# A decoder layer whose delta-rule stage is cut in three, with the last part of one batch beside the first part of the next

### Which function is being tuned?

```python
q, k, v = (silu(short_conv(x @ W)) for W in (Wq, Wk, Wv))        # taps over 4 tokens
beta = sigmoid(x @ Wb)
q, k = l2norm(q), l2norm(k)
A = inverse(I + strict_lower(beta * k @ k.T))                     # by chunks
u, w = A @ (beta * v), A @ (beta * k)
delta = q @ S + incl_lower(q @ k.T) @ (u - w @ S); S = S + k.T @ (u - w @ S)
ms = mix(concat(conv3(v), conv15(v), conv31(v))) @ channel_mixer
gate = [x, mean|ms|, mean|delta|, mean|v|]
wts = softmax(gelu(gate @ fusion_w1 + fusion_b1) @ fusion_w2 + fusion_b2)
o = rmsnorm(wts0 * ms + wts1 * delta + wts2 * v) @ Wo
x1 = layernorm(x + o)
```

### What does the change do?

Stage A becomes A1 (sums, norms and the first 8 steps of the inverse), A2 (the other 12 steps and the states) and L (mixing, gate, norm). A run now holds A2 and L of batch i+1 and A1 of batch i+2: A2 has slots 0 to 15 of 38, and L and A1 share slots 16 to 37. L gets a bank ring and tiles of its own (one bank, shared with F), and A keeps two banks. The taps are cut too: 70 of the 98 stand beside A1 of their batch, 28 beside A2. Segments of B, R and F get new slots; the projections hold one tile instead of three. The products of constants ahead of four steps of the inverse (8 + 5 + 5 + 5 a batch) go, the others stay. ScalarE copies v for the gate, one copy a batch.

```diff
@@ -53,8 +53,8 @@
 F_USES = ["k_proj", "v_proj", "q_proj"]
 A_USES = (["sums", "k_tok", "v_tok", "k_chan"]
           + [f"{s}{c}" for s in INVERSE for c in range(NC)]
-          + ["u0", "wT1", "S0", "o0", "u1", "o1"]
-          + ["mix", "ms", "statT", "hid0", "hid1", "logit", "oT", "attn"])
+          + ["u0", "wT1", "S0", "o0", "u1", "o1"])
+L_USES = ["mix", "ms", "statT", "hid0", "hid1", "logit", "oT", "attn"]
...
-LATE = ["u0", "S0", "u1", "o1", "mix", "ms", "statT", "hid", "logit", "fuse", "gate", "rms", "oT",
-        "attn", "norm"]
+HEAD = INVERSE.index("W")
 SEGMENTS = dict(
-    A=["sums", "k_tok", "k_chan"] + INVERSE + LATE,
+    A2=INVERSE[HEAD:] + ["u0", "S0", "u1", "o1"],
+    L=["mix", "ms", "statT", "hid", "logit", "fuse", "gate", "rms", "oT", "attn", "norm"],
+    A1=["sums", "k_tok", "k_chan"] + INVERSE[:HEAD],
...
-TAPS_AT = [3, 3, 3, 5, 3, 4, 4, 4, 4, 3, 4, 4, 5, 2, 4, 9, 4, 4, 4, 6, 2, 4, 0, 3, 4, 4]
-SEGMENTS["T"] = list(range(len(TAPS_AT)))
-LAST = len(SEGMENTS["A"])
+TAPS_HERE = [2, 2, 3, 2, 2, 2, 2, 2, 2, 2, 3, 2, 2]
+TAPS_NEXT = [3] * 14 + [4] * 7
+SEGMENTS["T2"], SEGMENTS["T1"] = list(range(len(TAPS_HERE))), list(range(len(TAPS_NEXT)))
+LAST = 38
 
 BESIDE = dict(
-    A=range(LAST), T=range(len(TAPS_AT)),
-    B=[0, 1, 2, 4, 6, 7, 8, 9, 10, 12, 12, 13, 14, 16, 17, 18, 19, 20, 21, 25, 26, 27, 27, 27,
-       28, 30, 32, 33, 34, 34, 35],
-    R=[2, 3, 4, 4, 6, 6, 6, 8, 9, 10, 11, 12, 13, 15, 17],
-    F=[22, 23, 25, 25, 26, 26, 28, 28, 29],
+    A2=range(16),
+    L=[16, 17, 20, 21, 24, 26, 28, 30, 32, 34, 36],
+    A1=[18, 19, 22, 23, 25, 27, 29, 31, 33, 35, 37],
+    T2=range(13), T1=range(17, 38),
+    B=[0, 1, 2, 3, 4, 5, 6, 8, 8, 9, 10, 11, 11, 13, 13, 14, 15, 16, 17, 19, 20, 21, 23, 24, 25,
+       27, 28, 29, 31, 32, 33],
+    R=[1, 2, 3, 3, 4, 5, 5, 7, 8, 9, 10, 11, 12, 13, 14],
+    F=[4, 5, 6, 7, 8, 13, 13, 14, 16],
...
-        F = bank_ring(ctx, nc, "F", F_USES, psum[3:4])
-        A = bank_ring(ctx, nc, "A", A_USES, psum[0:3])
+        F = bank_ring(ctx, nc, "F", F_USES, psum[2:3])
+        L = bank_ring(ctx, nc, "L", L_USES, psum[2:3])
+        A = bank_ring(ctx, nc, "A", A_USES, psum[0:2])
         R = bank_ring(ctx, nc, "R", R_USES, psum[3:4])
...
-        pre = sb("pre", [P, 3, 2, 3 + T])
-        y = sb("y", [P, 3, 2, T])
-        th = sb("th", [P, 3, 2, T])
+        pre = sb("pre", [P, 2, 3 + T])
+        y = sb("y", [P, 2, T])
+        th = sb("th", [P, 2, 2, T])
...
-        y1 = W[0][0][:, :, :].rearrange("p (a h) t -> p a (h t)", a=2)
-        ms = W[0][2][:, :, :].rearrange("p (a h) t -> p a (h t)", a=2)
+        late = [sb(f"late{n}", [P, 2, T]) for n in range(2)]
+        y1 = late[0]
+        ms = sb("ms", [P, 2, T])
...
-                if not (isinstance(i, int) and i < 3):
-                    wait_read(R, pe, i - 3, "pos")
+                if not (isinstance(i, int) and i < 2):
+                    wait_read(L, pe, i - 2, "attn")
...
+            def stage_a1(i):
+                yield "sums"
+
+                bank = take(A, pe, i, "sums")
+                stream(A, i, "sums", 4)
...
-                waits = {"gramT": 8, "T8T": 5, "T32T": 5, "TT": 5}
-                for name in INVERSE:
...
+                steps = inverse_steps(i)
+                for name in INVERSE[:HEAD]:
                     yield name
-                    if name in waits:
-                        stream(A, i, f"{name}0", waits[name])
                     for c in range(NC):
                         steps[name](c)
 
+            def stage_a2(i):
...
+            def stage_l(i):
                 yield "mix"
                 if isinstance(i, int) and i == 0:
                     pe.wait_ge(consts_in, CONSTS)
 
                 pe.wait_ge(sem["taps"], total("taps", i, PER["taps"]))
-                bank = take(A, pe, i, "mix")
+                if not (isinstance(i, int) and i + 1 >= B):
+                    wait_read(F, pe, i + 1, "q_proj")
...
-                if not (isinstance(i, int) and i + 2 >= B):
-                    wait_read(F, pe, i + 2, "q_proj")
...
-            run(A=stage_a(0), F=stage_f(1))
-            run(A=stage_a(1), B=stage_b(0), F=stage_f(2))
-            run(A=stage_a(2), B=stage_b(1), R=stage_r(0), F=stage_f(3))
+            run(A1=stage_a1(0))
+            run(A2=stage_a2(0), F=stage_f(1), L=stage_l(0), A1=stage_a1(1))
+            run(A2=stage_a2(1), B=stage_b(0), F=stage_f(2), L=stage_l(1),
+                A1=stage_a1(2))
+            run(A2=stage_a2(2), B=stage_b(1), R=stage_r(0), F=stage_f(3), L=stage_l(2),
+                A1=stage_a1(3))
             with pe.Fori(2, B - 2) as i:
-                run(A=stage_a(i + 1), B=stage_b(i), R=stage_r(i - 1), F=stage_f(i + 2))
-            run(A=stage_a(B - 1), B=stage_b(B - 2), R=stage_r(B - 3))
+                run(A2=stage_a2(i + 1), B=stage_b(i), R=stage_r(i - 1), F=stage_f(i + 2),
+                    L=stage_l(i + 1), A1=stage_a1(i + 2))
+            run(A2=stage_a2(B - 1), B=stage_b(B - 2), R=stage_r(B - 3), L=stage_l(B - 1))
...
+            def stage_l(i):
-                read_out(A, i, "mix", y1[:, :, :], halves)
+                act.activation(vg[:, :, :], vt[:, :, :], ACT.Copy)
+                read_out(L, i, "mix", y1[:, :, :], halves)
                 yield "ms"
...
-            def taps(i):
-
-                begin(i, ("taps",))
-                for n in range(len(TAPS_AT)):
+            def taps(i, counts, first):
+
+                for n in range(len(counts)):
                     yield n
-                    for tap, scale, hf in TAP_ORDER[given["taps"]:given["taps"] + TAPS_AT[n]]:
+                    if n == 0:
+                        begin(i, ("taps",))
+                        given["taps"] = first
+                    if first == 0 and n == 0 and not (isinstance(i, int) and i == 0):
+                        wait_filled(L, dve, i - 1, "mix")
+                    for tap, scale, hf in TAP_ORDER[given["taps"]:given["taps"] + counts[n]]:
...
+            def taps_next(i):
+                return taps(i, TAPS_NEXT, 0)
+
+            def taps_here(i):
+                yield from taps(i, TAPS_HERE, sum(TAPS_NEXT))
                 end(("taps",))
```

More of the change, by code:

```diff
@@ L100 @@
 )
[L102 to L104 removed]
+TAPS_HERE = [2, 2, 3, 2, 2, 2, 2, 2, 2, 2, 3, 2, 2]
+TAPS_NEXT = [3] * 14 + [4] * 7
+SEGMENTS["T2"], SEGMENTS["T1"] = list(range(len(TAPS_HERE))), list(range(len(TAPS_NEXT)))
+LAST = 38
 BESIDE = dict(
[L107 to L111 removed]
+    A2=range(16),
[6 more added lines that the diff above has]
+    F=[4, 5, 6, 7, 8, 13, 13, 14, 16],
 )
 def order(names):
[L117 removed]
+    return [(name, segment) for n in range(LAST)
+            for name in ("A2", "L", "A1", "B", "R", "F", "T2", "T1") if name in names
             for at, segment in zip(BESIDE[name], SEGMENTS[name]) if at == n]
@@ L269, in decoder_layer @@
         vt = sb("vt", [P, NC, D])
+        vg = sb("v_gate", [P, NC, D])
         vb = sb("vb", [P, NC, D])
@@ L286, in decoder_layer @@
         acc = sb("acc", [P, 3, 2, T])
-        y1 = W[0][0][:, :, :].rearrange("p (a h) t -> p a (h t)", a=2)
-        ms = W[0][2][:, :, :].rearrange("p (a h) t -> p a (h t)", a=2)
+        late = [sb(f"late{n}", [P, 2, T]) for n in range(2)]
+        y1 = late[0]
+        ms = sb("ms", [P, 2, T])
         st = sb("st", [P, NC, 3 * H])
         gst = sb("gst", [P, T])
-        hdn = [W[n][1][:, :, :].rearrange("p (a h) t -> p a (h t)", a=2) for n in range(2)]
+        hdn = late
         lg = sb("lg", [P, NC * H, 3])
@@ L296, in decoder_layer @@
         wts = sb("wts", [P, NC * H, 3])
-        o1 = W[1][2][:, :, :].rearrange("p (a h) t -> p a (h t)", a=2)
+        o1 = late[1]
         o2 = sb("o2", [P, NC, D])
@@ L301, in decoder_layer @@
         rrms = sb("rrms", [P, NC * H])
-        oT = W[1][0][:, :, :].rearrange("p (a h) t -> p a (h t)", a=2)
+        oT = late[0]
         bns = sb("bns", [P, NC, 6])
@@ L634, in stage_f, with inverse_steps @@
                 chan_product(F, i, "q_proj", wqkv_sb[:, 0, :, :], xT_sb)
[L636 to L659, removed]
+            def inverse_steps(i):
                 def chunk(c):
@@ L711, in stage_a @@
                                                   [f"T32T{c}"])
-                waits = {"gramT": 8, "T8T": 5, "T32T": 5, "TT": 5}
-                for name in INVERSE:
-                    yield name
-                    if name in waits:
-                        stream(A, i, f"{name}0", waits[name])
+                return steps
+            def stage_a1(i):
+                yield "sums"
+                bank = take(A, pe, i, "sums")
+                stream(A, i, "sums", 4)
+                pe.wait_ge(sem["sq"], total("sq", i, 2))
+                for c in range(NC):
+                    for t in range(2):
+                        for hf in range(2):
+                            at = c * 8 + t * 4 + hf * 2
+                            mm(wide(bank, at, 2), sq[:, t, hf, c * P:(c + 1) * P],
+                               widened(headsel_sb[:, :]))
```

(137 more changed lines are left out.)

59 lines of the change are left out of this document (22 added, 37 removed).

### Where does the old version spend its time?

One profiled execution on the slowest core, in us unless ns is written; L12 is line 12 of the kernel. 1 busy time (PEld: TensorE's weight loads), 2 busy tenths in 40 slices (PEclk: granted clock), 3 DMA queues, 4 the chain that ended last, 5 costly groups with the idle time before them and its releaser, 6 DMA issues. The chain is left out here.

```text
span 1598.2 us, 25750 instructions
## 1 busy us (share of the span) xinstructions
PE 1284.7 (80%) x9008; PEld 1039.2 (65%) x9008; DVE 1055.2 (66%) x2387; ACT 737.7 (46%) x1185; POOL 397.5 (25%) x303
## 2 busy tenths in 40 slices
PE   4886898688879778887888798788765299999992
PEld 3674776576567557755765675576443189999992
DVE  4976865895689378748856893785343256776764
ACT  1321765476365636554653556366467033333320
POOL 4203103331322241133113222411112112322223
PEclk8998999899899989998999899899777599999996
DMA  7100000000100000000001000000200114444314
GB/s 301 45 1 24 5 1 21 8 22 1 28 8 15 8 22 11 11 22 9 22 1 28 9 15 2 21 9 14 105 11 13 49 22 104 125 138 108 96 21 125
DMA packets 37827, 64.07 MB, mean 40 GB/s; under 512 B 8573, under 2 KB 27494, under 8 KB 34762
## 3 DMA queue, kind: packets, MB, share of 16 engines
q1 hardware_dynamic: 28250, 44.75, 8.5%
q0 software_dynamic: 9456, 17.71, 5.1%
HBM read 39.36 MB, written 22.09 MB: 38 GB/s over the span
## 5 line engine op out<-in xcount | busy, mean ns | idle before, releaser
L1285 DVE SCALAR_TENSOR_TENSOR acc<-vpad,msw,acc 128x256 f32<-128x256 f32 x736 | 326.9, 513 | 5.1
L1000 ACT ACTIVATE nhat<-bank 120x512 f32<-120x512 f32 x320 | 174.0, 601 | 68.6 <-PE bank L557 67.9
L557 PE MATMUL bank<-ixp,sel 97*120 97x256 bf16 x640 | 116.1, 298 | 62.5 <-ACT nhat L1000 49.3
L1107 ACT ACTIVATE nhat<-nhat 120x2048 f32<-120x2048 f32 x80 | 153.5, 1919 | 4.4
L557 PE MATMUL bank<-masks 128*128 128x512 bf16 x496 | 133.8, 409 | 23.0 <-DVE o L1392 15.0
L1000 ACT ACTIVATE W<-bank 128x512 f32<-128x512 f32 x168 | 95.7, 598 | 106.6 <-PE bank L557 61.4
L1783 POOL TENSOR_TENSOR prod<-gs,Qs 128x512 f32<-128x512 f32 x40 | 52.4, 1310 | 369.7 <-ACT gs L1000 248.4
L557 PE MATMUL bank<-w_part,hT_part 128*128 128x256 f32 x1152 | 140.1, 284 | 0.0
L557 PEld LDWEIGHTS bank<-w_part,hT_part 128*128 128x128 f32 x1152 | 138.7, 192 | 0.0
L557 PE MATMUL bank<-xeT_part,w_part 128*128 128x512 f32 (+1 forms) x768 | 137.2, 340 | 1.5 <-DVE xeT_part L1595 1.5
L557 PEld LDWEIGHTS bank<-ixp,sel 97*120 97x120 bf16 x640 | 74.9, 143 | 92.1 <-ACT nhat L1000 71.3
(11 more groups left out here) (257 smaller groups left out, 2540.2 us busy)
## 6 DMA issues: line engine op xcount, KB each, us to landing
w<-in_w SPq DMA_DIRECT2D x16, 1024.0 KB, 9.4
expert_in<-gs POOLq DMA_DIRECT2D x6, 1056.0 KB, 13.1
xe<-expert_in SPq DMA_DIRECT2D x8, 792.0 KB, 6.3
xT<-in_xT SPq DMA_DIRECT2D x8, 256.0 KB, 2.8
xT_fusion<-in_xT SPq DMA_DIRECT2D x8, 256.0 KB, 2.6
x_tok<-in_x_tok SPq DMA_DIRECT2D x8, 256.0 KB, 2.6
y_rows<-x SPq DMA_DIRECT2D x8, 256.0 KB, 3.6
fx<-y_rows SPq DMA_DIRECT2D x8, 256.0 KB, 5.1
```

The source lines that it names most:

```text
L557: return nc.tensor.matmul(o, lhsT, rhs, start=first, stop=last)
L1000: nc.scalar.activation(dst, view(bank), func, **kw).then_inc(was_read(ring, use), 1)
L1107: act.activation(nhat[half][:, :, :], nhat[half][:, :, :], ACT.Relu, scale=-1.0, bias=1.0).then_inc(sem["nhat"], 1)
L1285: ins = dve.scalar_tensor_tensor(dst, src, w, dst, ALU.mult, ALU.add)
```

### What were the times without the change?

| | before |
|---|---|
| time, median of 3 runs | 1597.38 us |
| profiled execution, its own time | 1600.05 us |
| its span | 1598.2 us |
| PE busy (TensorE matmul) | 1284.7 us (80%) |
| DVE busy (VectorE) | 1055.2 us (66%) |
| ACT busy (ScalarE) | 737.7 us (46%) |
| POOL busy (GpSimd) | 397.5 us (25%) |
| mean granted TensorE clock | 0.91 |

### What was predicted before the run?

Head and late part were taken as bound by chains of short steps, the gain as limited by summed work. Six periods save 6 x 21 = 126 us; 16 us taken back leaves 110 us: 1488 us, between 1440 and 1550.

### What happened to the run time?

The edit cost 6.5% of the run time.

The changed kernel takes 1700.09 us, the median of 4 runs (1698.96 to 1703.75), against 1597.08 us for the kernel before in the same runs: ratio 1.0654, 95% interval 1.0641 to 1.0667. It is 103 us slower.

What follows compares the result with a forecast made beforehand.

Steps and rivals of the forecast that it cites:

- the joint stretch: Late part of one batch beside the next head: about 38.8 + 19.1 = 58 us, VectorE's work in the two stretches.
- the sum of the work as the limit: Whole period: TensorE's 121.2 us of work, less about 6 us, leaves 115 us; VectorE has 104.7 us.
- filled to 0.91: Whole period: TensorE filled as in the rest, 48.5/53.0 = 0.91, gives a period of 126 us, 21 us less.
- the first half, the rest: First half of the new period: expected to be the long one, with the routing stage and projections beside the rest.
- 6 us a period for the products of constants: TensorE: 23 of a batch's 62 constant matmuls go, at 0.27 us each, about 6 us.
- The way to the other side: All 38 slots keep 3.9 us, nothing won per period, extra head added: about 1640 us; chance of slower 0.07.
- the extra head at the start: First period: carries one head more, costing up to 47 us in the slower case.

### Why was the prediction wrong?

The main cause of the 103 us: to put the late part (mixing, gate, norm) beside the next head (sums, norms, the first 8 steps of the inverse), the change moved other stages from beside the head to beside the rest (the other 12 steps and the states): 10 of the 15 segments of the stage that ends the cross attention and routes, and the first 9 of the 31 segments of the cross attention. In the rest TensorE was already busy 45.2 of 49.7 us, and this stretch grew to 80.2 us. With only these placements made in the kernel before (and the projections three slots later at their start), without any split, it took 1673.8 us against 1596.1 us: 77.7 us of the loss. The stretch of late part and head got only 14.8 us shorter, and most of that is no overlap either. In that run without a split the two, one after the other, took 81.5 us; in the changed kernel, side by side, 83.6 us.

Point by point:

- The prediction took the late part and the head for two chains whose waits would fill each other, and priced the joint stretch by VectorE's work, 58 us. This step failed first. The work was foreseen well (55.2 us of VectorE and 56.5 us of TensorE in it), but the stretch took 83.6 us. With the late part put ahead of the head again, inside the changed kernel, it was 85.7 us, so the alternation saves 2.1 us there, and 1.7 and 0.2 us in the next two periods. Each engine has its instructions in one fixed order, and in it the next step of one chain stands behind the next step of the other. TensorE sat idle for 11.8 us in front of the turn of the gated output, while the head's next product, whose operands were written some 20 us earlier, stood behind it. When that product was put in front, TensorE waited 10.0 us for a read-out behind the gate steps on VectorE, and 7.0 us for the start of the cross attention; the time was 1702.1 us, unchanged. The Trainium skill ("TensorE: Matmul & The Clock Gate", section "Architectural detail: the array is 16× 32×32, not 1× 128×128") says that ScalarE and VectorE are strict FIFOs (first in, first out) and that TensorE's queue can pull weight loads ahead of matmuls under way. As to TensorE the trace agrees: no matmul went ahead in those 11.8 us.
- It took the sum of the work as the limit (115 us of TensorE a period) and supposed that TensorE would be filled to 0.91, as in the old rest: 126 us. This step failed too, and it is the one that gave the size. The fill is 121.5/163.8 = 0.74. The 0.91 was read in a stretch of 394 matmuls with few waits; with other stages' work moved into it, 470 matmuls, the same stretch is filled to 65.0/80.2 = 0.81. There TensorE waits for VectorE, whose read-outs of the inverse stand behind other stages' steps (7.6 us, before 1.5 us), and for the attention's output (3.2 us). The Trainium skill ("Perfetto Trace Analysis", section "Optimization Strategy") says that interleaving stretches whose most-contended engine differs may help; here the 83.6 us side by side against 81.5 us in turn show that it did not in this order.
- It said that the first half, the rest, would be the long one, since the routing stage and the projections stand beside it. The rest did grow, but it is the shorter half, 80.2 against 83.6 us. The size was left as 126 - 58 = 68 us. This stretch alone gives back twice what the other wins (30.5 against 14.8 us). Nothing in the sum priced the work that leaves the head: with nothing of the cross attention or the routing beside it, the head falls from 50.1 to 32.6 us, which shows that its "idle" time had been filled by stages that now need another place.
- It counted 6 us a period for the products of constants that go. They do go (133.8 to 70.0 us recorded over the span), but TensorE's busy time per period stays: 75.1 + 45.2 = 120.3 us before, 121.5 us after, 6.5 us more than the 115 us of the forecast. The granted clock in the rest fell from 1.00 to 0.84, and products right behind a wait run slower: sixteen products of one shape took 2.05 us before the 11.8 us wait, at a granted clock of 1.00 (2.4 GHz), and 3.62 us after it, at 0.50 (1.2 GHz). With the products put back the mean clock stayed 0.87 and the time rose to 1726.6 us, so the lower clock does not come from taking them out.
- The way to the other side that it named, every slot (place in the fixed order, 38 a period) keeping its length, with about 1640 us, was the right kind and still too mild: a slot grew from 146.9/38 = 3.9 to 163.8/38 = 4.3 us. Its price of up to 47 us for the extra head at the start was too high: the first mixing product came 5.7 us later.
- The place of the taps, ahead of the gate steps in VectorE's order, is a second cause. With the same taps placed elsewhere the changed kernel took 1660.6 us, 39.5 us less, and the shared stretch 77.1 us. The length of the taps is not: with most taps cut short to 2 columns both kernels get faster, by 88.0 and 72.1 us, and 87.9 us stay between them.

Open: how the 77.7 us divide between the two stages that were moved together, and how much of it is the lower clock (in that run half of the 9.0 us that a period grew is TensorE's same work taking longer, half is idle time); and the 25 us between that run and the changed kernel, where the projections stand beside the rest too, the delta rule has two banks in place of three, the taps are placed otherwise, and the head of the first batch runs alone. These were not tried one by one. Two of them have a number. The place of the taps, with 39.5 us, is worth more than these 25 us, so the split with its taps placed well may even win a little; that is not shown. And the wait for the inverse's read-outs in the rest, one of which stands behind the projections' convolution, is 7.6 us in the changed kernel and 2.8 us in the run without a split:

```profile
PE bank L557 <- DVE Tb L1311: 2.8, 2, 2.1
```

### What carries over to other kernels?

Idle time inside a chain of short steps belongs to whatever stands beside it: before a chain is moved, write down which other stages fill it now and where they will go, and price that place by its own fill. Two chains that share the engines, alternating in one fixed order, can take nearly as long as one after the other; test it by putting them in sequence, which here made their stretch 0.2 to 2.1 us longer. A cap from the sum of an engine's work is a bound on the gain, and the fill read in its best stretch does not carry over to a stretch with more stages beside it (here 0.91 and 0.81).

### What did the runs show of the hardware that was not expected?

VectorE was busy 71% of a period before (104.6 of 148.1 us), and yet cutting its work there to 82.1 us, by taps of 2 columns, made the kernel before 4.5% faster (1596.3 to 1524.2 us). The same cut made the changed kernel, in which TensorE waits much longer for VectorE, faster by not much more: 5.2% (1700.1 to 1612.1 us).

Three taps that take 1.28 us in quiet stretches of the timeline took 3.76 us in the changed kernel at 595.3 us, while GpSimd had its products of masks and the next product (`prod`) under way. The two rows, and GpSimd's beside the second:

```profile
603.57 1.28 DVE L1324 SCALAR_TENSOR_TENSOR acc<-vpad,msw,acc 128x256 f32<-128x256 f32 x3
...
595.26 3.76 DVE L1324 SCALAR_TENSOR_TENSOR acc<-vpad,msw,acc 128x256 f32<-128x256 f32 x3 [0.48 <-DVE Ta L1351]
...
595.99 1.33 POOL L1820 TENSOR_TENSOR XT<-XT,masks 128x512 f32<-128x512 f32 x1
597.28 1.46 POOL L1846 TENSOR_TENSOR prod<-gs,Qs 128x512 f32<-128x512 f32 x1
```

In the kernel before, a mask product on VectorE took 0.68 us alone and 1.55 us beside GpSimd's:

```profile
582.29 0.68 DVE L1323 TENSOR_TENSOR XT<-XT,masks 128x512 f32<-128x512 f32 x1
...
583.83 1.55 DVE L1323 TENSOR_TENSOR XT<-XT,masks 128x512 f32<-128x512 f32 x1
...
583.05 1.78 POOL L1756 TENSOR_TENSOR XT<-XT,masks 128x512 f32<-128x512 f32 x1 [2.15 <-DVE XT L1323]
```

The Trainium skill ("GPSIMD Engine Reference", section "1. Specifications") says that VectorE instructions with two SBUF inputs contend with GpSimd for SBUF; these rows agree. One mask product does not fit: it began at 583.00 us, 0.05 us ahead of GpSimd's record, and took 0.69 us; spans on GpSimd are rough in the trace, and no run tested it alone.
